# Two heads at once on row groups of the array for attention scores, and 32-column weights in the value product of 16-wide heads, in a twelve-layer decoder

## The chip, the cores and the metric

One core of a Trainium2 chip runs the whole program. The metric is the device time of one execution in microseconds; every figure of a stage comes from one profiled execution, the others from three runs.

## What is computed

The input is x, 8 batches of 256 tokens of 256 features in fp32, and a context of 8 x 256 x 192. Twelve layers each add to x what they compute from its layer norm. Nine of them are attention, and only these are touched:

```
x = x + attn(layernorm(x))        # layers 0 3 5 6 9
x = x + attn(layernorm(x), ctx)   # layers 1 4 7 10
q, k, v = h @ Wq, h_or_ctx @ Wk, h_or_ctx @ Wv      # (+ biases in 0, 1, 3, 6)
scores = q @ k.T * scale                            # per head
out = softmax(scores + mask) @ v @ Wo (+ bo)
```

| layer | heads x width | what is particular |
|---|---|---|
| 0 | 16 x 16 | window mask of 128 keys back, 4 key and value heads |
| 1 | 8 x 32 | keys and values from the context |
| 3 | 16 x 16 | norm inside, q and k normalized to length 1 |
| 4, 7 | 16 x 64 | context |
| 5 | 16 x 16 | only the 128 tokens of highest gate attend |
| 6 | 16 x 16 | |
| 9 | 16 x 64 | causal mask |
| 10 | 8 x 64 | context |

Layer 2 is a token mixer, 8 and 11 are mixtures of experts.

## The kernel before

Batches go in four pairs (the loop of L632), each pair of 512 tokens. `attention` builds every layer but has two inner schedules: the general one, and a direct one for layer 3 (`direct_tensor` and its fellows), which computes scores with keys on the partitions and so needs no transposes of the probabilities.

A pair begins with the preparation, an ordered list of small products (hT, q, k, v; in layer 3 qk and its transposes) that TensorE writes into eight PSUM banks in turn, and that ScalarE or VectorE, named for each step in the list, copies to SBUF (L678 on, L703 to L710 for queries on ScalarE, L924 to L931 on VectorE). Heads of 16, 32 or 64 features are packed, so that a chunk of 128 partitions holds `per` = 8, 4 or 2 heads. For the score product the keys stay packed, and each query chunk is copied `per` times: copy j is multiplied by column j of `hm`, which is the scale on the partitions of head j and zero elsewhere. A score matmul then runs over all 128 partitions, and the zeros drop the other heads.

Then come the steps, two heads each, 16 steps a pair (8 in layers 1 and 10) and a few more at the end. Step s holds, in this order on TensorE:

- scores of step s: for each of its two heads two matmuls (one for each half of the queries), each with 128 weight columns and 256 moving columns (128 keys in layer 5). In layers 0 and 9 a bf16 matmul with the identity first writes the mask into the bank (L811), and the first query half needs 128 keys. The two heads write to two PSUM banks, and two steps alternate between two pairs of banks;
- transposes of the probabilities of step s-1 (L831), eight, six with a mask;
- the out product when eight or sixteen heads are through (L840);
- the value product of step s-2 (L871), four matmuls, into bank 6. In 64- and 32-wide layers and in layer 3 (L493) the weights are V's 64 or 32 columns, and each head writes its own partitions. In layers 0, 5 and 6 (`wide`) V is spread into `Vm`, 128 columns a head with 16 of them filled and the rest zero, and all heads of a chunk add up in the bank;
- after the last head of a chunk, transposes of the reciprocal sums (L879).

`CS` is the number of steps that fill a chunk of 128 output partitions: 1 in the 64-wide layers, 2 in layer 1, 4 in the 16-wide ones. ScalarE makes in a step four exps with row sums (L726), the copy of one head's transposed probabilities (L735), and, at the end of a chunk, ob's copy (L743). VectorE makes the two maxima (L995), the other head's copy (L1002), and at the end of a chunk the reciprocals (L1008) and the product of ob with them (L1032). In the steps from NS-7 to NS-3 VectorE also makes the norm of the next pair. GpSimd spreads the reciprocals (L666). Semaphores count scores, maxima, probabilities, transposes and copies; TensorE's scores of step s wait for the probabilities of step s-2.

Before the pairs of a layer VectorE (L605) and GpSimd (L621) zero `Vm` in wide layers, and VectorE makes `hm` and `bqm`, the query bias times `hm` (L611 to L616).

One fp32 matmul is recorded as two instructions (passes). So a step of layer 6 has 8 passes of scores, 8 of transposes and 8 of values.

## Time and profile before

| | |
|---|---|
| median of 3 runs | 3962.49 us (3960.76 to 3962.72) |
| span of the profiled execution | 3959.3 us |
| TensorE busy | 3480.0 us, 88% |
| VectorE busy | 1860.7 us, 47% |
| ScalarE busy | 1487.1 us, 38% |
| GpSimd busy | 348.6 us, 9% |
| score matmuls of the general schedule (L815) | 3328 passes, 730.8 us |
| value matmuls of the general schedule (L871) | 3328 passes, 517.2 us |
| probability transposes (L831) | 2944, 409.9 us |

No time of its own is recorded for the profiled execution beside its span. Times of matmuls are from a model of their ends, so that neighbours overlap on paper; where a length matters it is taken from one start to the next. Four pairs of a layer look alike, and one is read for all.

### The profile page before, as it was taken

The numbers are of one execution on the slowest core, as the hardware profiler recorded it, in microseconds if no ns is written. First come the engines' busy times: TensorE is split into PE (matmuls) and PEld (weight loads), VectorE is DVE, ScalarE is ACT, GpSimd is POOL, SyncE is SP. The second block draws the span as 40 slices with busy tenths as digits, with TensorE's granted clock in tenths as the row PEclk, the third lists the DMA queues.
The fourth block names the chain that finished last, engine by engine and source line by source line (L and its number), as shares of the span: only waits on it lengthen the run. The fifth ranks groups of instructions, "written<-read, shape, count | busy, mean of one in ns | idle before, by whom it ended". The sixth has DMA issues, their size and how long they took to land. (4 is left out here: it accounts for less than half of the span.)

```text
span 3959.3 us, 50295 instructions
## 1 busy us (share of the span) xinstructions
PE 3480.0 (88%) x16860; PEld 2445.6 (62%) x16860; DVE 1860.7 (47%) x4553; ACT 1487.1 (38%) x4840; POOL 348.6 (9%) x734
## 2 busy tenths in 40 slices
PE   7999976888999996689999999989999999972994
PEld 6787654555566765568886667664566665651663
DVE  5655675444444545555554445515444553543001
ACT  4554533333334443345554434400234443430110
POOL 1000001000000100000000001000001100114003
PEclk9999987888999998899999999998999999995997
DMA  1000001000000000010000000040000000013112
GB/s 46 0 0 16 8 16 44 0 0 0 17 4 4 4 0 14 0 44 0 0 0 26 4 4 4 0 191 0 23 1 0 0 0 10 4 65 153 48 59 75
DMA packets 18573, 87.51 MB, mean 22 GB/s; under 512 B 2287, under 2 KB 10702, under 8 KB 15041
## 3 DMA queue, kind: packets, MB, share of 16 engines
q1 hardware_dynamic: 15424, 79.03, 5.3%
q0 software_dynamic: 3072, 7.50, 0.7%
q8 instruction: 42, 0.69, 0.1%
q14 instruction: 35, 0.28, 0.0%
HBM read 72.74 MB, written 14.68 MB: 22 GB/s over the span
## 5 line engine op out<-in xcount | busy, mean ns | idle before, releaser
L726 ACT ACTIVATE Pb<-ps,nm 128x256 f32<-128x256 f32 (+1 forms) x1664 | 726.8, 448 | 801.9 <-DVE nm L995 742.0
L815 PE MATMUL ps<-work 128*128 128x256 f32 (+1 forms) x3328 | 730.8, 356 | 0.9 <-ACT work L695 0.8
L995 DVE TENSOR_REDUCE nm<-ps 128x2 f32<-128x512 f32 (+1 forms) x896 | 548.6, 630 | 211.8 <-PE ps L815 206.7
L815 PEld LDWEIGHTS ps<-work 128*128 128x128 f32 x3328 | 563.0, 191 | 82.5 <-issue 8.7
L871 PE MATMUL ps<-PT,work 128*64 128x256 f32 (+4 forms) x3328 | 517.2, 363 | 2.0
L831 PE MATMUL ps<-ident,Pb 128*128 128x128 f32 x2944 | 409.9, 274 | 20.2 <-ACT PT L735 13.8
L871 PEld LDWEIGHTS ps<-PT,work 128*64 128x64 f32 (+2 forms) x3328 | 337.1, 155 | 101.2 <-issue 42.8
L831 PEld LDWEIGHTS ps<-ident,Pb 128*128 128x128 f32 x2944 | 347.5, 141 | 75.6 <-ACT Pb L726 25.5
L666 POOL COPY rexp<-rs 128x128 f32<-128x128 f32 x560 | 151.0, 298 | 2327.7 <-DVE rs L1008 2313.5
L778 PE MATMUL ps<-hT,arena 128*128 128x512 f32 (+1 forms) x576 | 276.8, 640 | 72.0 <-PEq L197 69.8
L726 ACT ACTIVATION_READ_ACCUMULATOR Pb<-ps,nm 128x1 f32 x1664 | 335.4, 202 | 0.0
L1032 DVE TENSOR_TENSOR work<-ob,ps 128x256 f32<-128x256 f32 (+1 forms) x288 | 119.2, 414 | 378.5 <-ACT ob L743 376.1
L1002 DVE COPY PT<-ps 128x512 f32<-128x512 f32 (+2 forms) x448 | 262.5, 586 | 16.1 <-PE ps L831 16.1
L840 PE MATMUL ps<-arena,work 128*128 128x256 f32 x1120 | 254.3, 381 | 2.3 <-DVE work L1032 2.3
L778 PEld LDWEIGHTS ps<-hT,arena 128*128 128x128 f32 x576 | 118.2, 210 | 217.2 <-issue 215.8
L735 ACT ACTIVATE PT<-ps 128x512 f32<-128x512 f32 (+2 forms) x448 | 236.1, 527 | 21.9 <-PE ps L831 21.9
L954 DVE COPY work<-ps 128x512 f32<-128x512 f32 x112 | 77.4, 691 | 323.1 <-PE ps L788 323.1
L840 PEld LDWEIGHTS ps<-arena,work 128*128 128x128 f32 x1120 | 207.8, 190 | 30.1 <-DVE work L1032 3.3
L709 ACT ACTIVATE work<-ps,hm 128x512 f32<-128x512 f32 (+1 forms) x176 | 102.0, 652 | 304.8 <-PE ps L778 280.3
L930 DVE TENSOR_SCALAR work<-ps,hm 128x512 f32<-128x512 f32 (+1 forms) x176 | 113.3, 697 | 168.6 <-PE ps L778 160.1
L781 PE MATMUL ps<-cT,arena 96*128 96x512 f32 x352 | 153.8, 592 | 0.0
L788 PE MATMUL ps<-arena,cT 96*128 96x512 f32 (+1 forms) x384 | 153.8, 557 | 0.0
(245 smaller groups left out, 3702.9 us busy)
## 6 DMA issues: line engine op xcount, KB each, us to landing
work<-moe SPq DMA_DIRECT2D x10, 2048.0 KB, 27.3
arena<-moe SPq DMA_DIRECT2D x6, 2048.0 KB, 14.4
arena<-w SPq DMA_DIRECT2D x2, 4224.0 KB, 13.2
cT<-ctxT SPq DMA_DIRECT2D x16, 384.0 KB, 3.4
arena<-w SPq DMA_DIRECT2D x1, 4096.0 KB, 13.5
xb<-work SPq DMA_DIRECT2D x2, 2048.0 KB, 9.1
Pb<-xb SPq DMA_DIRECT2D x8, 512.0 KB, 4.8
arena<-w SPq DMA_DIRECT2D x2, 1282.0 KB, 5.7
```

The costliest lines, as they stand in the source:

```text
L666: nc.gpsimd.tensor_copy(k.rexp[:, n % 2, q, :].rearrange("p (h d) -> p h d", d=L.dh), rs.unsqueeze(2).to_broadcast([P, L.per, L.dh])).then ...
L726: nc.scalar.activation(k.Pb[:, s % 2, m, 0:keys], k.ps[:, 2 * (s % 2) + j, q * S:q * S + keys], ACT.Exp, bias=k.nm[:, s, m:m + 1], accum_o ...
L735: nc.scalar.activation(seen(k.PT[:, u % 2, 1, :]), seen(k.ps[:, 5, :]), ACT.Copy).then_inc(k.pT_copied_a, 1)
L778: i = nc.tensor.matmul(out[:, 0:NT], wq[:, m, c * P:(c + 1) * P], k.hT[:, m, 0:NT], start=m == 0, stop=m == KD - 1)
L781: i = nc.tensor.matmul(out[:, 0:NT], wk[:, m, c * P:(c + 1) * P], kv_in[0:kr, m, 0:NT], start=m == 0, stop=m == KD - 1)
L788: i = nc.tensor.matmul(out[:, 0:w], kv_in[0:kr, m, t * P:(t + 1) * P], wv[:, m, c0:c0 + w], start=m == 0, stop=m == KD - 1)
L815: i = nc.tensor.matmul(bank[:, q * S:q * S + keys], k.QT[:, h, a * L.TB + q * P:a * L.TB + (q + 1) * P], KT[:, c, a * L.TB:a * L.TB + keys ...
L831: i = nc.tensor.transpose(k.ps[:, 4 + j, o:o + P], k.Pb[:, u % 2, 2 * j + qt, kt * P:(kt + 1) * P], k.ident[:])
L840: i = nc.tensor.matmul(k.ps[:, 7, q * D:(q + 1) * D], OT[:, c, o:o + P], wo[:, c, :], start=c == 0, stop=c == L.NC - 1)
L871: i = nc.tensor.matmul(out, v, k.PT[:, u % 2, j, kt * L.TB:(kt + 1) * L.TB - q0], start=start, stop=stop, skip_group_check=True)
L995: nc.vector.tensor_reduce(k.nm[:, s, 2 * j:2 * j + L.nt], src, AX.X, ALU.max, negate=True).then_inc(k.negmax_ready, 1)
L1002: nc.vector.tensor_copy(seen(k.PT[:, u % 2, 0, :]), seen(k.ps[:, 4, :])).then_inc(k.pT_copied_v, 1)
```

## The change

`Attn` gets an order of the heads within a chunk of 128 partitions (for 16-wide heads 0 2 4 6 1 3 5 7), a number of query copies `parts` (2 for 16-wide heads, 1 otherwise), and `place(h)`, which names for a head its chunk, its rows (32 of them for 16- and 32-wide heads, 64 for 64-wide) and its query copy. The score matmuls read only these rows of queries and keys. The two heads of a step always lie in different rows. The loops are turned, so that one query half of both heads follows the other, and with a mask both heads' masks come first. Query copies fall from 8, 4 or 2 a chunk to 2, 1 or 1; for 16-wide heads the two copies keep the even and the odd half of each 32 rows (`par`), for the others the copy is only scaled. In the wide layers a head's value weights are 32 columns, 16 filled and 16 zero, and its product goes to the 32 partitions of its place; two heads of successive steps add up there. `Vm` shrinks to a quarter and is zeroed by VectorE alone. The host permutes weight columns and rows for the new order. The number of passes stays as it was.

```diff
+        self.parts = 2 if dh == 16 else 1
+        self.order = [2 * g + j for j in range(2) for g in range(4)] if dh == 16 else list(range(self.per))
+        self.rows = max(dh, 32)
...
+    def place(self, h):
+
+        c, slot = h // self.per, self.order.index(h % self.per)
+        first = slot * self.dh // self.rows * self.rows
+        return c, slice(first, first + self.rows), c * self.parts + slot % self.parts
...
-        VM_V = L.nt * L.H * P // 2
-        Vm = W[:, V0:V0 + 2 * L.nt * L.H * P]
+        Vm = W[:, V0:V0 + 2 * L.nt * L.H * 32]
...
-                for j in range(2):
-                    h = 2 * g + j
-                    for kt in range(2):
+                for kt in range(2):
+                    for j in range(2):
+                        c, rows, qc = L.place(2 * g + j)
                         o = a * S + kt * P
-                        i = nc.tensor.matmul(k.ps[:, 2 * (s % 2) + j, kt * S:(kt + 1) * S], KT[:, h // L.per, o:o + P],
-                                             k.QT[:, h, a * S:(a + 1) * S], start=True, stop=True)
-                    i.then_inc(k.scores_ready, 1)
+                        i = nc.tensor.matmul(k.ps[:, 2 * (s % 2) + j, kt * S:(kt + 1) * S], KT[rows, c, o:o + P],
+                                             k.QT[rows, qc, a * S:(a + 1) * S], start=True, stop=True)
+                        if kt:
+                            i.then_inc(k.scores_ready, 1)
...
             if L.wide:
-                nc.vector.memset(Vm[:, 0:VM_V], 0.0)
+                nc.vector.memset(Vm, 0.0)
...
-            ind = k.ind[L.dh]
-            nc.vector.tensor_scalar(k.hm[:, 0:L.per], ind[:], L.scale, None, ALU.mult).then_inc(k.chain_v, 1)
+            if L.dh == 16:
+                nc.vector.tensor_scalar(k.hm[:, 0:2], k.par[:], L.scale, None, ALU.mult).then_inc(k.chain_v, 1)
+            else:
+                nc.vector.memset(k.hm[:, 0:1], L.scale).then_inc(k.chain_v, 1)
...
-            if L.wide:
-                nc.gpsimd.memset(Vm[:, VM_V:], 0.0)
...
                     elif kind in ("q", "qkT"):
-                        for j in range(L.per):
-                            h = c * L.per + j
+                        for j in range(L.parts):
+                            h = c * L.parts + j
...
-                        for j in range(2):
-                            h = 2 * g + j
-                            c = h // L.per
-                            bank = k.ps[:, 2 * (s % 2) + j, :]
-                            if masked:
-                                nc.tensor.matmul(bank, k.identb[:], k.mask[L.mask][:].rearrange("p q n -> p (q n)"),
+                        if masked:
+                            for j in range(2):
+                                nc.tensor.matmul(k.ps[:, 2 * (s % 2) + j, :], k.identb[:],
+                                                 k.mask[L.mask][:].rearrange("p q n -> p (q n)"),
                                                  start=True, stop=False, skip_group_check=True)
-                            for q in range(L.nt):
-                                keys = P * (q + 1) if masked else L.TB
+                        for q in range(L.nt):
+                            keys = P * (q + 1) if masked else L.TB
+                            for j in range(2):
+                                c, rows, qc = L.place(2 * g + j)
                                 i = nc.tensor.matmul(
-                                    bank[:, q * S:q * S + keys],
-                                    k.QT[:, h, a * L.TB + q * P:a * L.TB + (q + 1) * P],
-                                    KT[:, c, a * L.TB:a * L.TB + keys],
+                                    k.ps[:, 2 * (s % 2) + j, q * S:q * S + keys],
+                                    k.QT[rows, qc, a * L.TB + q * P:a * L.TB + (q + 1) * P],
+                                    KT[rows, c, a * L.TB:a * L.TB + keys],
                                     start=not masked, stop=True, skip_group_check=masked)
-                            i.then_inc(k.scores_ready, 1)
+                                if q == L.nt - 1:
+                                    i.then_inc(k.scores_ready, 1)
...
                                 if L.wide:
-                                    v = Vm[:, ((a * L.nt + kt) * L.H + h) * P:][:, 0:P]
-                                    out = k.ps[:, 6, q0:L.TB]
-                                    start, stop = first and j == 0 and kt == 0, last and j == 1 and kt == L.nt - 1
+                                    v = Vm[:, ((a * L.nt + kt) * L.H + h) * 32:][:, 0:32]
+                                    out = k.ps[L.place(h)[1], 6, q0:L.TB]
+                                    start, stop = g % 2 == 0 and kt == 0, g % 2 == 1 and kt == L.nt - 1
```

The query copies change alike on both engines. Also changed: the fill of `Vm` on VectorE (the same number of copies, other patterns), the pattern of GpSimd's L666 in wide layers, and a few small constants at the program's start.

## Rows read from the trace of the kernel before

**Rows 1.** The page: span, and busy time, share and instructions of each engine.

```profile
span 3959.3 us, 50295 instructions
...
PE 3480.0 (88%) x16860; PEld 2445.6 (62%) x16860; DVE 1860.7 (47%) x4553; ACT 1487.1 (38%) x4840; POOL 348.6 (9%) x734
```

**Rows 2.** Windows of layers 1, 3, 4, 5, 6; last PEclk, DMA share, GB/s.

```profile
347.00:380.00 33.00, 33.00 (x214) 24.94 (x213) 22.64 (x58) 20.80 (x76) 2.29 (x8) 1.00 0.00 1
...
663.00:713.00 50.00, 49.31 (x270) 31.95 (x268) 16.74 (x51) 20.58 (x35) 0.00 (x0) 0.99 0.00 1
1050.00:1120.00 70.00, 70.00 (x422) 53.60 (x421) 43.68 (x102) 39.92 (x150) 7.42 (x28) 1.00 0.00 1
1527.00:1553.00 26.00, 21.51 (x157) 18.28 (x156) 17.87 (x81) 14.81 (x78) 0.95 (x3) 1.00 0.01 1
1744.00:1810.00 66.00, 66.00 (x368) 58.63 (x367) 37.91 (x81) 37.81 (x141) 1.71 (x6) 1.00 0.00 1
```

**Rows 3.** Timeline of TensorE, layer 6: start, length, then what.

```profile
1772.51 1.04 PE L831 MATMUL ps<-ident,Pb 128*128 128x128 f32 x8
1773.38 1.89 PE L871 MATMUL ps<-PT,work 128*128 128x256 f32 x8
1775.12 1.89 PE L815 MATMUL ps<-work 128*128 128x256 f32 x8
1776.84 1.04 PE L831 MATMUL ps<-ident,Pb 128*128 128x128 f32 x8
```

**Rows 4.** Timeline of TensorE, layer 0.

```profile
42.48 0.38 PE L811 MATMUL ps<-mask_window,identb 128*128 128x512 bf16 x1
...
44.22 0.82 PE L831 MATMUL ps<-ident,Pb 128*128 128x128 f32 x6
44.88 1.47 PE L871 MATMUL ps<-PT,work 128*128 128x256 f32 x8
46.19 0.38 PE L811 MATMUL ps<-mask_window,identb 128*128 128x512 bf16 x1
```

**Rows 5.** Timeline of TensorE, layer 3.

```profile
668.24 1.06 PE L493 MATMUL ps<-PT,work 128*32 128x256 f32 x8
669.24 1.99 PE L458 MATMUL ps<-work 128*128 128x256 f32 x8
671.16 1.06 PE L493 MATMUL ps<-PT,work 128*32 128x256 f32 x8
```

**Rows 6.** Timeline of all engines, layer 4.

```profile
1077.09 1.09 PE L871 MATMUL ps<-PT,work 128*64 128x256 f32 x8
...
1078.11 0.44 PE L879 MATMUL ps<-ident,rexp 128*128 128x128 f32 x2
...
1079.45 0.69 DVE L995 TENSOR_REDUCE nm<-ps 128x2 f32<-128x512 f32 x1
...
1080.24 0.47 ACT L726 ACTIVATE Pb<-ps,nm 128x256 f32<-128x256 f32 x1 [1.30 <-DVE nm L995]
...
1082.05 0.61 ACT L735 ACTIVATE PT<-ps 128x512 f32<-128x512 f32 x1
...
1082.96 0.42 DVE L1032 TENSOR_TENSOR work<-ob,ps 128x256 f32<-128x256 f32 x1 [1.28 <-ACT ob L743]
```

**Rows 7.** Timeline of ScalarE, layer 10, first exps of two successive steps.

```profile
3323.12 0.47 ACT L726 ACTIVATE Pb<-ps,nm 128x256 f32<-128x256 f32 x1 [1.79 <-DVE nm L995]
...
3326.96 0.47 ACT L726 ACTIVATE Pb<-ps,nm 128x256 f32<-128x256 f32 x1 [1.15 <-DVE nm L995]
```

**Rows 8.** Timeline of ScalarE, preparation of layer 0.

```profile
24.16 5.47 ACT L706 ACTIVATE work<-ps,bqm,hm 128x512 f32<-128x512 f32 x8 [9.50 <-PE ps L778]
```

**Rows 9.** Groups of 14 to 31 us: busy, mean ns, idle before.

```profile
L811 PE MATMUL ps<-mask_window,identb 128*128 128x512 bf16 x1 | 0.4, 376 | 1.6 <-ACT work L692 1.6
```

**Rows 10.** Timeline of all engines, preparation of layer 3.

```profile
653.46 5.36 DVE L930 TENSOR_SCALAR work<-ps,hm 128x512 f32<-128x512 f32 x8 [2.12 <-PE ps L770]
...
659.47 3.78 PE L458 MATMUL ps<-work 128*128 128x256 f32 x8 [4.34 <-DVE work L922]
```

More of the change, by code:

```diff
@@ L117, in __init__ @@
         self.bqm = sb("bqm", [P, 16])
-        self.ind = {d: sb(f"ind{d}", [P, P // d]) for d in (16, 32, 64)}
+        self.ind = sb("ind", [P, 4, 2])
+        self.par = sb("par", [P, 2])
         self.Pb = sb("Pb", [P, 2, 4, S])
@@ L664, in _ @@
                     for q in range(L.nt):
-                        rs = k.rs[:, n * L.CS:(n + 1) * L.CS, :].rearrange("p s (j q) -> p (s j) q", j=2)[:, :, q]
-                        nc.gpsimd.tensor_copy(
-                            k.rexp[:, n % 2, q, :].rearrange("p (h d) -> p h d", d=L.dh),
-                            rs.unsqueeze(2).to_broadcast([P, L.per, L.dh])).then_inc(k.rexp_ready, 1)
+                        rs = k.rs[:, n * L.CS:(n + 1) * L.CS, :]
+                        if L.wide:
+                            rs = rs.rearrange("p s (j q) -> p j s q", j=2)[:, :, :, q]
+                            to = k.rexp[:, n % 2, q, :].rearrange("p (j s d) -> p j s d", j=2, d=L.dh)
+                            rs = rs.unsqueeze(3).to_broadcast([P, 2, L.CS, L.dh])
+                        else:
+                            rs = rs.rearrange("p s (j q) -> p (s j) q", j=2)[:, :, q]
+                            to = k.rexp[:, n % 2, q, :].rearrange("p (h d) -> p h d", d=L.dh)
+                            rs = rs.unsqueeze(2).to_broadcast([P, L.per, L.dh])
+                        nc.gpsimd.tensor_copy(to, rs).then_inc(k.rexp_ready, 1)
             @block.scalar
@@ L923, in _ @@
                     elif kind in ("q", "qkT"):
-                        for j in range(L.per):
-                            h = c * L.per + j
+                        for j in range(L.parts):
+                            h = c * L.parts + j
                             if kind == "q" and L.qkv_bias:
@@ L934, in _, with heads @@
                         t, c0, w = c
[L935 to L942 removed]
+                        tile = W[:, V0 + t * L.H * 32:V0 + (t + 1) * L.H * 32].rearrange(
+                            "p (m b j x) -> p m b j x", m=2 * L.nch, b=2, j=2)
+                        for b in range(2):
+                            to = tile[:, :, b, :, 16 * b:16 * b + 16]
+                            spread = [P, 2 * L.nch, 2, L.dh]
+                            def heads(x):
+                                if L.rep > 1:
+                                    return x.rearrange("p (m d) -> p m d", d=L.dh).unsqueeze(2).to_broadcast(spread)
+                                return x.rearrange("p (m b j d) -> p m b j d", b=2, j=2, d=L.dh)[:, :, b]
+                            mine = heads(src[:, 0:L.NV])
                             if L.qkv_bias:
[L944 to L945 removed]
+                                i = nc.vector.tensor_tensor(to, mine, heads(k.w(layer, "bv", A)), ALU.add)
                             else:
@@ L1584, in _copies, with _slots @@
     return np.broadcast_to(w, (w.shape[0], L.kvh, L.rep, L.dh)).reshape(w.shape[0], L.inner)
+def _slots(w, L):
+    if L.dh != 16:
+        return w
+    heads = [c * L.per + x for c in range(L.nch) for x in L.order]
+    return w.reshape(w.shape[0], L.H, L.dh)[:, heads].reshape(w.shape)
 def _cols(b):
@@ L1599, in _pack_attn @@
         w, b = a[n + "qkv_w"].T, a[n + "qkv_b"]
+        w, b = w.copy(), b.copy()
+        for first in (0, D):
+            w[:, first:first + D] = _slots(w[:, first:first + D], L)
+            b[first:first + D] = _slots(b[None, first:first + D], L)[0]
         wo = a[n + "out_w"].T.reshape(L.nch, 2, 4, L.dh, D).transpose(0, 2, 1, 3, 4).reshape(D, D)
@@ L1616, in _pack_attn @@
             bo = a[n + "bo"]
[L1617 to L1618 removed]
+    parts = [_rows(_slots(wq, L)), _rows(_slots(_copies(wk, L), L), L.kr),
+             _rows(wv, L.kr), _rows(_slots(wo.T, L).T if L.wide else wo)]
     if L.qkv_bias:
[L1620 removed]
+        parts += [_cols(_slots(bq[None], L)), _cols(_slots(_copies(bk, L), L)), _spread(bv)]
     if L.out_bias:
```

38 lines of the change are left out of this document (13 added, 25 removed).

## The prediction

> **What bounds the kernel now.** I read the page's first part first: TensorE is busy for 88% of the span and the next engine for 47% [rows 1], so the question is in which stretches TensorE sets the pace. The windows answer that by layer: in layers 1, 4 and 6 it is busy for the whole window, in layer 3 for 49.31 of 50 us, in layer 5 for 21.51 of 26 [rows 2]. The granted clock is 1.00 in all of them but layer 3 with 0.99, which is the 2.4 GHz level. Busy ends are modelled, though, so a window full of TensorE can still hide a loop of other engines; that needs the timelines.
>
> In layer 6 a step is four blocks: 8 passes of transposes take 0.87 us from start to start, 8 passes of the padded value product 1.74, 8 passes of scores 1.72, with nothing between them [rows 3]. One fp32 matmul is two passes, and a pass of 256 columns takes 0.216 us. The step is 4.33 us and TensorE's alone. Layer 0 is the same with masks: 3.71 us from block to block, of it 1.74 for masks and scores, 0.66 for six transposes, 1.31 for values [rows 4]. Layer 3 has no transposes: values 1.00 us, scores 1.92, step 2.92 [rows 5]. Its value product already has 32-column weights, and that block shows what a column group is worth: 8 passes in 1.00 us, where one after another they would take 1.73. So the two heads' passes run side by side, four slots of 0.216 (0.86), and a round trip in and out of that mode costs 1.00 + 1.92 - 0.86 - 1.73 = 0.33 us.
>
> In layer 4 the timeline shows a second limit. The exps of a step start at 1080.24, the ScalarE copy of PT at 1082.05, ob's copy 0.48 later, VectorE's product (L1032) at 1082.96; then comes the next maximum, at most the product's own 0.42 later, and from one maximum to the exps it frees is 0.79 (1079.45 to 1080.24) [rows 6]. Added: 1.81 + 0.48 + 0.43 + 0.42 + 0.79 = 3.93 us at most, a loop through ScalarE and VectorE against a step of 3.99. Layer 10 shows it bare: its exps start 3.84 apart, after an idle 1.15 that the maximum ends [rows 7]; I take 3.85. So 64-wide layers have 0.14 us a step to give and not more.
>
> **The change, part by part.** All per pair of batches, four pairs a layer.
>
> Scores on row groups. The program keeps every pass, but two heads now sit in different rows of the array. By the nearest row, the column groups [rows 5, 6], four slots replace eight: -0.86 a step where keys are 256. What no row shows is the switch between row groups and whole-array work. From below I take nothing, from above the dear half of the measured round trip, about 0.2. The way from columns to row groups replaces the one from columns to whole, no change; from row groups to transposes is new, and I take 0.15 (about half of the round trip's 0.33), because the array changes its division there as it does between columns and whole. The Trainium skill, "TensorEngine Tiling (Array Packing)", Key Properties, says that a change of tiling mode drains TensorE. By that rule zero is out for the new switch; the 0.33 of layer 3 agrees with it [rows 5].
>
> No wait is added and no transfer moved. The first head's scores are whole after four slots as before, the second's 0.86 sooner, so VectorE's second maximum follows its first without a gap.
>
> Layer 3: 2.92 - 0.86 = 2.06, no new switch, since scores follow values directly. 14 full steps save 12.0; the steps with r and the first one give back 0.65.
>
> Layer 6: scores -0.86, values in 32-column weights -0.86, column round trip +0.33, row switch +0.15: 4.33 to 3.08, -1.25. 13 steps give 16.2; the value blocks behind the last scores +1.6, r and out steps and the start -0.7: 17 a pair, 68.
>
> Layer 0: masks stay whole (0.43), then a switch (0.15), scores 0.65 where they took 1.30, switch 0.15, values 0.66 for 1.31, round trip 0.33: 3.71 to 3.02, -0.69. 13 steps 9.0, tail and start +0.7.
>
> Fewer query copies. In layer 0 the first mask waits 1.6 us for ScalarE [rows 9], whose eight copies took 5.47 us, 0.68 each [rows 8]; six fewer are 4.1, so the wait goes whole and the value product's end is next: 1.7. In layer 3 VectorE makes eight in 5.36 and the first score waits 4.34 [rows 10]; six fewer are 4.0 on each engine, but the transposes before them and the copies left stay, so I count 3.4. Together: layer 0 11.4 a pair, 45.6; layer 3 14.7, 59. The end of layer 3 is norm work of VectorE and gains nothing. In the other layers copies lie beside TensorE's products [rows 2] and I count nothing; the cover is those products, and where it ended a copy would cost 0.68.
>
> Layers 4 and 7: TensorE's step falls from 3.99 to 3.99 - 0.86 + 0.15 + 0.16 (out of columns by way of the r transposes) = 3.44, and the loop of 3.85 takes over. Six steps give 0.14 each; the later ones, which carry the next pair's norm on VectorE, sit on the loop already. Shorter out product entry +0.5, start -0.4: 1 a pair, 4 a layer. Layers 9 and 10 are on the loop: 0 and -1. Layer 1 has ob and product only every second step, so its loop is lighter: at most 8 x 0.5 = 4, at least 0 as in layer 10, because VectorE's norm fills most of its eight steps; I take 2, 8 in all.
>
> Layer 5 (128 keys) waits for its chain from score to value product [rows 2]; the chain gets two switches and loses four slots of 0.109: between -6 and +6, I take 2 us slower.
>
> GpSimd's zeroing of Vm and the constants: at nothing. VectorE's own zeroing of the same size and the layer's norm stay beside it; if that cover were gone, the few us of one fill per wide layer would show. Host-side weight order costs no device time, POOL's rexp copies keep their count.
>
> Sum: 45.6 + 8 + 59 + 4 + 4 - 2 + 68 + 0 - 1 = 185.6. The span 3959.3 [rows 1] becomes 3773.7; the median of the runs, 3962.49, lies 3.2 above the span, which I keep: **3777 us**.
>
> **Rivals.** *Strict order* (0.17). In the score blocks the program issues both passes of one head, then both of the other. If the next head may start only when the second pass before it has started, four slots become five: 0.216 x 52 steps in layers 3 and 6, less in layer 0 (0.109 and 0.216 mixed), about 35 to 38: **3813**. Serial loads of 128 columns would cost nearly the same. Against it: column groups, issued four and four, took 1.02 from 1077.09 to 1078.11 [rows 6], four slots. The Trainium skill, "TensorE: Matmul & The Clock Gate", Part 3, The mechanism, has matmuls strictly in program order in start and end. By it the column blocks should take seven slots, 1.51; the measured 1.02 does not agree, so the chance stays low.
>
> *The loop binds more widely* (0.08): in layers 0 and 6 the four steps a pair with ob and product take 3.85 instead of 3.0 to 3.1: 2 x 16 x 0.8 = 25, **3802**. For it: one such step per four cannot run ahead by more than two buffers. Against: layer 6 has the loop at a quarter of the steps only.
>
> *Turns* (0.07), the other side: row groups do not run side by side at all, each pass starts 0.216 after the one before, and every score block still pays its switches, 0.35 a step with the way in. Then layers 4 and 7 lose 16 each, 9 loses 16, 1 loses 8, 10 and 5 lose 4 each (64), while values in columns and shorter preparation keep 24 in layer 6, 8 in layer 0, 11 in layer 3 (43): +21, **3983**, slower by 0.5%. It decides from the point where the second head starts over 0.1 us after the first. For it: no row of this trace has two row groups. Against it: the column groups do.
>
> *The clock* (0.03): with half the array idle the granted clock falls to 1.2 GHz in layers 0, 3 and 6, which doubles some 340 us of TensorE work: **4300**. Against: 0.99 in layer 3 and 1.00 in layer 5, which is idle for a sixth [rows 2].
>
> *Nothing left* (0.02): gains of TensorE given back to waits elsewhere so that the sum is within 0.2%, 8 us, about what a measurement of this kernel can tell from no change.
>
> **Numbers.** My own case has 0.63. Its low end has the row switches at nothing (52 steps in layer 6 with 0.15 and 52 in layer 0 with 0.3: 23), layer 3's wait gone whole (4), layer 1 at its bound (8) and layer 5 at its bound (8): 43 lower, 3734. Its high end joins strict order (36), switches at 0.2 in 104 steps (5), layer 5 at its other bound (4) and nothing from layers 1, 4 and 7 (16): 61 higher, 3838. Both lesser rivals lie inside; 0.12 is outside, all on the slow side. Faster by over 0.2%: 0.63 + 0.17 + 0.08 = 0.88; within 0.02; slower 0.10.
>
> **What would show it.** In layer 6 a score block of 8 passes from start to start near 1.0 us and a step of 3.0 to 3.1; in layer 3 a step near 2.06 and the first score's wait near 1; in layer 0 no wait for ScalarE before the first mask. In layer 4 exps 3.85 apart with TensorE idle about 0.4 a step. The forecast is wrong if a score block takes over 1.2 us, if exps in layer 6 wait for maxima, if layer 4's step passes 3.99, or if a clock below 0.9 stands in the windows of layers 0, 3 or 6.

## The result and the profile after

The changed kernel takes 3867.96 us in the median of 4 runs (3864.74 to 3869.87), the kernel before 3961.72 (4 runs). The ratio is 0.9763, 95% interval 0.9749 to 0.9776: 2.4% faster. The forecast was 3777 us with a range of 3734 to 3838. The direction was right, the size twice too large, and the measured time lies above the range.

The page of the kernel after, its first lines (busy time by engine and the granted clock in 40 slices); they answer to [rows 1]:

```profile
span 3868.1 us, 49901 instructions
...
PE 3321.1 (86%) x16800; PEld 1979.3 (51%) x16860; DVE 1724.6 (45%) x4389; ACT 1382.7 (36%) x4676; POOL 333.3 (9%) x728
...
PEclk9999985688999996579999999999999999985997
```

Two dips stand in the clock's line, slices 7 to 8 and 16 to 18. In the windows below the last three figures are the granted clock (PEclk), the DMA share and GB/s. Whole layers as windows show where they lie, first the kernel before, layers 3 and 5 from their first score to the first score of the next attention layer:

```profile
659.50:1054.10 394.60, 329.99 (x1433) 207.15 (x1434) 164.54 (x420) 125.50 (x228) 26.66 (x31) 0.88 0.01 4
...
1527.30:1744.50 217.20, 156.30 (x904) 126.11 (x905) 124.94 (x512) 86.20 (x386) 12.59 (x18) 0.86 0.05 20
```

and the same windows of the kernel after, with one in the middle of cold steps of layer 3 (at 1.2 GHz), one of warm ones (at 2.4), and two at the beginning of layer 5:

```profile
615.50:993.10 377.60, 320.86 (x1434) 172.29 (x1434) 150.29 (x398) 105.92 (x206) 26.44 (x31) 0.76 0.01 4
...
1463.20:1713.30 250.10, 203.82 (x907) 119.50 (x906) 113.64 (x488) 77.24 (x362) 7.32 (x17) 0.58 0.04 17
...
620.00:640.00 20.00, 20.00 (x81) 9.58 (x78) 0.35 (x1) 6.35 (x12) 0.00 (x0) 0.50 0.00 1
820.00:840.00 20.00, 20.00 (x150) 10.75 (x150) 5.78 (x10) 10.75 (x20) 0.00 (x0) 1.00 0.00 0
1463.20:1466.70 3.50, 2.76 (x25) 1.77 (x24) 2.28 (x10) 2.28 (x13) 0.00 (x0) 1.00 0.00 0
1466.70:1495.20 28.50, 27.98 (x135) 14.72 (x133) 15.46 (x69) 12.61 (x66) 0.95 (x3) 0.50 0.00 1
```

In layer 3 the clock fell from 0.88 to 0.76 on average, in layer 5 from 0.86 to 0.58. The third row is the telling one: TensorE busy for all of 20 us, and granted half its clock throughout. The last two begin with layer 5's first score: its clock is up for the first 3.5 us of the steps and down for the rest of them. "Not granted" below is the window's length times one minus this share: 394.6 x 0.12 = 47 us before and 377.6 x 0.24 = 91 after in layer 3, 30 and 105 in layer 5.

By layer, in the same manner (the difference of first scores in the two traces; the first line adds the 2.1 us by which layer 0's first mask comes earlier):

| from the first score of | before | after | change | forecast |
|---|---|---|---|---|
| 0 | 316.4 | 278.4 | -40.1 | -45.6 |
| 1 (with the mixer, layer 2) | 312.2 | 308.3 | -3.9 | -8 |
| 3 | 394.6 | 377.6 | -17.0 | -59 |
| 4 | 473.2 | 470.1 | -3.1 | -4 |
| 5 | 217.2 | 250.1 | +32.9 | +2 |
| 6 | 388.6 | 324.9 | -63.7 | -68 |
| 7 (with layer 8) | 714.2 | 716.3 | +2.1 | -4 |
| 9 | 453.7 | 457.0 | +3.3 | 0 |
| 10 to the end | 658.3 | 656.6 | -1.7 | +1 |
| sum | | | -91.2 | -185.6 |

Of the 94 us that are missing, 42 are in layer 3, 31 in layer 5 and 21 in small parts over the other layers. The mechanism that the change is made for works as forecast. Layer 6 on TensorE, the lines that answer to [rows 3]:

```profile
1743.69 1.13 PE L832 MATMUL ps<-work 32*128 32x256 f32 x8
1744.75 1.09 PE L849 MATMUL ps<-ident,Pb 128*128 128x128 f32 x8
1745.77 1.06 PE L889 MATMUL ps<-PT,work 128*32 128x256 f32 x8
1746.77 1.13 PE L832 MATMUL ps<-work 32*128 32x256 f32 x8
```

Eight score passes take 1.06 us from start to start where they took 1.72, the value product 1.00 for 1.74, and the step 3.08, which is the number of the forecast. Layer 3 has two speeds. The timeline of TensorE in its first pair, and then in its third:

```profile
624.98 2.08 PE L468 MATMUL ps<-work 32*128 32x256 f32 x8
626.99 1.93 PE L504 MATMUL ps<-PT,work 128*32 128x256 f32 x8
628.85 2.08 PE L468 MATMUL ps<-work 32*128 32x256 f32 x8
...
839.62 1.13 PE L468 MATMUL ps<-work 32*128 32x256 f32 x8
840.68 1.06 PE L504 MATMUL ps<-PT,work 128*32 128x256 f32 x8
841.67 1.13 PE L468 MATMUL ps<-work 32*128 32x256 f32 x8
```

A step takes 3.87 us in the first and 2.06 in the third, with the same instructions. The whole first pair takes 102.7 us from first score to first score, the second 97.5, the third 78.1; before they took 94 each. The granted clock was 0.50 at the first score of the first and second pair and 1.00 at that of the third and fourth. In the first two it came back 55.8 and 45.3 us behind the first score. In layer 5 a step settles at 1.92 us in all four pairs, where most took 1.1 to 1.5 before.

The loop through ScalarE and VectorE is there too. Layer 4 after the change, all engines, which answers to [rows 6]:

```profile
1009.46 0.40 ACT L760 ACTIVATE ob<-ps 128x256 f32<-128x256 f32 x1
1009.89 0.42 DVE L1053 TENSOR_TENSOR work<-ob,ps 128x256 f32<-128x256 f32 x1 [1.54 <-ACT ob L760]
1010.23 1.28 DVE L1016 TENSOR_REDUCE nm<-ps 128x2 f32<-128x512 f32 x2
...
1011.01 0.47 ACT L743 ACTIVATE Pb<-ps,nm 128x256 f32<-128x256 f32 x1 [1.15 <-DVE nm L1016]
...
1014.85 0.47 ACT L743 ACTIVATE Pb<-ps,nm 128x256 f32<-128x256 f32 x1 [1.15 <-DVE nm L1016]
```

ob's copy, the product 0.43 behind it, the maxima 0.34 behind that, the exps 0.78 behind those, and the next exps 3.84 after these. TensorE's own step is now 3.48.

### The profile page after: what moved, and what is told of

The parts are those of the page before. It is cut to its first block and busy times, and to the rows that moved or that the text cites. A ratio compares the mean times of both kernels' runs of the same rounds, so it can differ in the third digit from the quotient of the medians.

```text
span 3868.1 us, 49901 instructions
## 1 busy us (share of the span) xinstructions
PE 3321.1 (86%) x16800; PEld 1979.3 (51%) x16860; DVE 1724.6 (45%) x4389; ACT 1382.7 (36%) x4676; POOL 333.3 (9%) x728
## 5 line engine op out<-in xcount | busy, mean ns | idle before, releaser
L1016 DVE TENSOR_REDUCE nm<-ps 128x2 f32<-128x512 f32 (+1 forms) x896 | 523.0, 627 | 143.5 <-PE ps L832 140.4
L849 PE MATMUL ps<-ident,Pb 128*128 128x128 f32 x2944 | 475.2, 290 | 110.9 <-ACT PT L752 52.2
L849 PEld LDWEIGHTS ps<-ident,Pb 128*128 128x128 f32 x2944 | 318.8, 144 | 296.4 <-ACT Pb L743 168.6
L832 PE MATMUL ps<-work 64*128 64x256 f32 (+3 forms) x3328 | 447.5, 390 | 0.0
L889 PE MATMUL ps<-PT,work 128*64 128x256 f32 (+3 forms) x3328 | 427.3, 377 | 2.0
L795 PE MATMUL ps<-hT,arena 128*128 128x512 f32 (+1 forms) x576 | 289.4, 664 | 69.8 <-PEq L207 67.6
L832 PEld LDWEIGHTS ps<-work 64*128 64x128 f32 (+1 forms) x3328 | 271.6, 193 | 147.1 <-issue 87.3
L889 PEld LDWEIGHTS ps<-PT,work 128*64 128x64 f32 (+1 forms) x3328 | 192.2, 126 | 151.0 <-issue 85.7
L726 ACT ACTIVATE work<-ps,hm 128x512 f32<-128x512 f32 (+1 forms) x72 | 46.9, 663 | 333.5 <-PE ps L795 308.9
L760 ACT ACTIVATE ob<-ps 128x256 f32<-128x256 f32 (+1 forms) x288 | 113.0, 392 | 79.9 <-PE ps L889 79.9
```

Of the source, the lines that this page charges most:

```text
L795: i = nc.tensor.matmul(out[:, 0:NT], wq[:, m, c * P:(c + 1) * P], k.hT[:, m, 0:NT], start=m == 0, stop=m == KD - 1)
L832: i = nc.tensor.matmul(k.ps[:, 2 * (s % 2) + j, q * S:q * S + keys], k.QT[rows, qc, a * L.TB + q * P:a * L.TB + (q + 1) * P], KT[rows, c, ...
L849: i = nc.tensor.transpose(k.ps[:, 4 + j, o:o + P], k.Pb[:, u % 2, 2 * j + qt, kt * P:(kt + 1) * P], k.ident[:])
L889: i = nc.tensor.matmul(out, v, k.PT[:, u % 2, j, kt * L.TB:(kt + 1) * L.TB - q0], start=start, stop=stop, skip_group_check=True)
L1016: nc.vector.tensor_reduce(k.nm[:, s, 2 * j:2 * j + L.nt], src, AX.X, ALU.max, negate=True).then_inc(k.negmax_ready, 1)
```

## The experiments

Theory A: passes that use only some rows or columns of the array, with little whole-array work between them, keep the granted clock at 1.2 GHz where it is low, and let it fall in layer 5. Rival B: the low clock only follows from waits, or from the mode switches. Theory L, for the small gains in the 64-wide layers: the loop above. All ratios below are to the kernel before in the same set of runs.

### Layer 5's parts undone one at a time

First its scores on whole rows again (`Attn` gets a flag `whole` for one layer), and with them the eight query copies of a chunk:

```diff
-        self.parts = 2 if dh == 16 else 1
+        self.whole = name in ('L1_ffn',)
+        self.parts = self.per if self.whole else 2 if dh == 16 else 1
...
+    def score_rows(self, h):
+        return slice(0, P) if self.whole else self.place(h)[1]
```

> Layer 5 alone gets its old score product back: 128 rows, eight query copies a chunk; its value product stays on 32 columns, all else as in the changed kernel (3868 us; layer 5 there 250.1 us with 105.8 us of clock not granted, before the change 217.2 and 30.7). Theory A: in layer 5 the passes on parts of the array keep the granted clock at 1.2 GHz, and the score passes on row groups are enough for that. Then with whole scores the clock comes back, layer 5 takes about 220 and the program about 3838. If the 32-column values are enough by themselves, the layer stays near 250. Rival B: the clock is not the cause but follows from waits; the steps are long because of the array's mode switches in the chain. Then taking two of three switches away gives only about 0.3 us for each of 64 steps, 20 us, and the granted clock in the steps stays near 0.5.

Measured: 3822.2 us (3811.9 to 3832.1), ratio 0.9654 (0.9629 to 0.9679). Layer 5 as a window:

```profile
1438.60:1655.20 216.60, 160.11 (x906) 110.38 (x906) 119.93 (x506) 82.56 (x380) 7.33 (x17) 0.84 0.05 20
```

216.6 us at a mean of 0.84: the layer is where it was before the change, with its 32-column values kept. That is 33.5 us, and rival B, by which the clock would have stayed near 0.5, is out for this layer. The program gained 46, more than the layer: in this profiled run layer 3, whose code is untouched, took 348.6 us and not 377.6, because three of its four pairs and not two began at 2.4 GHz. The runs stand in two groups, near 3813 and 3831.

Then its value weights padded to 128 columns, with the scores left on row groups:

```diff
-                                    v = Vm[:, ((a * L.nt + kt) * L.H + h) * 32:][:, 0:32]
-                                    out = k.ps[L.place(h)[1], 6, q0:L.TB]
+                                    v = Vm[:, ((a * L.nt + kt) * L.H + h) * L.cols:][:, 0:L.cols]
+                                    out = k.ps[:, 6, q0:L.TB] if L.pad else k.ps[L.place(h)[1], 6, q0:L.TB]
```

> Layer 5 alone gets its padded value weights back (128 columns, 112 of them zero, all heads of a chunk adding up); its scores stay on row groups. Theory A, scores are enough for the low clock: layer 5 stays near 250 us and the program near 3868. Theory A in the form that all three blocks count together: the padded values lift the work of a step, the clock comes back for part of the layer, 220 to 240 us. Rival B: one switch round trip fewer, 0.3 us for 64 steps, about 20 us less at a clock that stays near 0.5.

Measured: 3865.4 us (3858.4 to 3871.6), ratio 0.9751 (0.9734 to 0.9767). Layer 5:

```profile
1470.50:1707.60 237.10, 181.53 (x905) 137.31 (x904) 113.45 (x502) 78.01 (x362) 7.32 (x17) 0.74 0.05 18
```

237.1 us at 0.74, between the two. Steps of 2.20 and of 1.24 stand side by side in one pair. So not the scores alone but the share of whole-array work in a step counts; rival B had the clock stay near 0.5.

### Layer 3's scores whole

The same flag for `L1_attn`. With whole scores come the eight query copies and the wait of 4.34 us ahead of the first score, so the preparation is that of the kernel before.

> Layer 3 alone gets its old score product back (128 rows, eight query copies a chunk), everything else as changed. In the changed kernel layer 3 takes 377.5 us, with 91.1 us of clock not granted, and the first two pairs run their steps at 3.87 us instead of 2.06. Theory A: whole scores let the clock rise within some 20 us of the first step in every pair, as before the change: steps of 2.92, about 46 us not granted, layer 3 near 394 us as before the change, the program near 3885. Rival B: the cold stretches come from the preparation's waits, which the change altered; whole scores leave pairs 1 and 2 cold through their steps, each 20 to 25 us longer than before, so layer 3 over 430.

Measured: 3889.6 us (3888.7 to 3892.0), ratio 0.9818 (0.9802 to 0.9835). Layer 3 in whole, and the first steps and later ones of its first pair:

```profile
618.80:1013.30 394.50, 329.51 (x1434) 206.97 (x1434) 161.85 (x416) 116.62 (x224) 26.47 (x31) 0.89 0.01 4
619.00:632.00 13.00, 13.00 (x59) 8.88 (x60) 0.00 (x0) 4.45 (x8) 0.00 (x0) 0.84 0.00 0
640.00:665.00 25.00, 25.00 (x138) 16.40 (x138) 11.32 (x33) 8.58 (x16) 0.00 (x0) 1.00 0.00 1
```

394.5 us, as before the change, and the clock is at 1.00 within the first steps. All four pairs still entered their steps at 0.50, and the clock came up 4.3 to 5.9 us behind the first score. So it did in the kernel before and in the run c1_before_late below: twelve entries with whole scores, all at 0.50, all up within 6.1 us. With row-group scores ten pairs entered at 0.50 in the profiled runs (two in the changed kernel, one, two and three in a1, a2 and a4, two in b2), and none came up within 45 us. Whole scores beside the same 32-column values bring the clock up; row-group scores beside them do not. Rival B expected cold pairs to stay cold in spite of whole scores, and is out. The four runs lie within 3.3 us, since no pair stays cold.

### Whole-array work in layer 3's wait

```diff
                         if c == 0:
+                            for _ in range(5):
+                                nc.tensor.matmul(out, k.ident[:], wq[:, 0, :], start=True, stop=True)
                             pe.wait_ge(k.sel_ready, TT)
```

> The changed kernel with five more fp32 matmuls of 128x128 by 512 columns in layer 3's preparation, ahead of the wait for the normalized q and k, where TensorE idles for 9.4 us. They write a bank that the transposes behind them overwrite, so nothing of the result depends on them. Theory A: work on the whole array right before the steps brings the clock up, and once up it stays up through steps on row and column groups, as it does in pairs 3 and 4 and in layer 6. Then all four pairs run at steps of 2.06, layer 3 falls from 377.5 to about 330 to 340, and the program to about 3828. Rival B': whether a pair is warm does not hang on the work before it; then the time stays at 3868 or grows by up to 4 times the 4 us by which the added work may outlast the wait, 3870 to 3885.

Measured: four runs at 3891.2, 3889.7, 3865.6 and 3821.5 us, the widest scatter of all kernels here. The expectation failed. In the profiled run (3891.2) only one of four pairs was warm. TensorE's timeline at the first:

```profile
602.64 4.46 PE L786 MATMUL ps<-arena,ident 128*128 128x512 f32 x10
612.15 3.68 PE L789 MATMUL ps<-ident,work 128*128 128x128 f32 x16 [5.06 <-DVE work L1001]
616.61 3.78 PE L468 MATMUL ps<-work 32*128 32x256 f32 x16 [0.78 <-DVE work L942]
```

and windows over the added work, over the transposes behind the wait, and over the steps:

```profile
602.60:607.10 4.50, 4.49 (x11) 1.72 (x10) 3.04 (x7) 2.47 (x10) 0.80 (x2) 1.00 0.00 0
611.00:616.60 5.60, 3.68 (x16) 3.28 (x16) 3.19 (x5) 1.86 (x3) 0.00 (x0) 0.50 0.00 0
617.00:672.00 55.00, 55.00 (x216) 26.94 (x214) 11.14 (x33) 15.09 (x28) 0.00 (x0) 0.50 0.00 1
```

The added passes ran at 1.00, 5.06 us of idling followed, and the clock was low when the steps began; 55 us of full work at 1.2 GHz came of it. The edit had moved the idle time but not closed it. So it was made again with ten matmuls (`range(10)`):

> As the run with five added matmuls in layer 3's preparation, but ten of them, some 8.9 us at 2.4 GHz where TensorE idles for 9.4. With five, TensorE stood idle for 5.1 us after them, and the granted clock then fell for just the stretch in which three of four pairs began their steps; such a pair stayed at 1.2 GHz for 13 steps. Theory A: with the wait filled the clock is up at the first step of every pair and stays: four pairs of 75 to 78 us (the last with the layer behind it near 99), layer 3 about 330, the program about 3820, with runs within 10 us of each other. Rival B': the clock at the first step does not hang on the work before it; pairs stay cold in one or more of four cases, the runs scatter over 20 to 70 us as before.

Measured: 3830.4 us (3828.6 to 3836.3), ratio 0.9672 (0.9656 to 0.9688), a scatter of 8 us. Timeline of TensorE, and windows over the preparation and over the second pair's beginning:

```profile
599.31 8.75 PE L786 MATMUL ps<-arena,ident 128*128 128x512 f32 x20
608.82 1.97 PE L789 MATMUL ps<-ident,work 128*128 128x128 f32 x16 [0.76 <-DVE work L1001]
```

```profile
599.00:612.00 13.00, 11.03 (x39) 5.61 (x37) 9.93 (x22) 4.36 (x13) 3.35 (x8) 1.00 0.00 0
...
612.00:956.80 344.80, 313.01 (x1492) 167.57 (x1492) 149.76 (x398) 105.38 (x206) 26.51 (x31) 0.87 0.01 5
687.40:714.00 26.60, 26.59 (x116) 13.28 (x116) 3.18 (x6) 7.98 (x15) 0.00 (x0) 0.55 0.00 0
```

With the idle time ahead of the transposes cut to 0.76 us every pair began at 2.4 GHz, the transposes took 1.97 us for 3.68, and layer 3 fell to 344.8 us. In two of four pairs the clock still fell, 2.2 and 2.4 us behind the first score, and stayed down for 24 us, six steps of 3.87. TensorE did not wait there: it was busy for 26.59 of 26.60 us.

### Whole-array work inside layer 3's steps

```diff
                 if s >= 2:
                     pe.wait_ge(k.probs_ready, 2 * (s - 1))
+                for j in range(2):
+                    nc.tensor.matmul(k.ps[:, 2 * (s % 2) + j, 0:S], k.ident[:], wq[:, 0, 0:S], start=True, stop=True)
```

> The changed kernel with two more fp32 matmuls of 128 rows, 128 columns and 256 moving columns in each step of layer 3, ahead of the scores and into the banks that the scores then overwrite: four passes, 0.86 us at 2.4 GHz. The row groups, the 32-column values and their mode switches all stay. Theory A: what keeps the clock down is too little work on the whole array, so a pair that begins at 1.2 GHz rises to 2.4 within some 25 us as before the change; warm steps of 2.06 + 0.86 + about 0.2 = 3.1, layer 3 near 400 us with about 45 us not granted, against 377.5 and 91.1. Rival B'': row-group passes or their switches as such hold the clock down; then cold pairs stay cold through 13 steps of about 5.8 and layer 3 goes beyond 430.

Measured: 3887.5 us (two runs), ratio 0.9813 (0.9793 to 0.9832). Layer 3:

```profile
617.50:1006.20 388.70, 335.66 (x1687) 192.62 (x1686) 150.34 (x398) 106.13 (x206) 26.47 (x31) 0.92 0.01 4
```

0.92 in the mean, 31 us not granted where it was 91, and full steps of 3.12 in all four pairs. That looks like the rise that theory A expects, but the run did not put the question. In all four pairs the clock was back at 1.00 2.1 to 2.3 us before the first score, and so before the first added pass. The run shows that warm steps stay warm, which the third and fourth pair of the changed kernel show without added passes; no cold entry met the dose. Nor did the passes pay: layer 3 took 388.7 us in place of 377.6.

Other traces have what this run left open. Steps of layer 6 hold row-group scores, 32-column values, every switch, and eight whole-array transposes. In the changed kernel its third pair fell to 1.2 GHz 3.0 us behind the first score, and came back after 6.8 us (1859.2 to 1866.0) and stayed:

```profile
1861.15 2.07 PE L832 MATMUL ps<-work 32*128 32x256 f32 x8
1863.15 1.97 PE L849 MATMUL ps<-ident,Pb 128*128 128x128 f32 x8
1865.05 1.53 PE L889 MATMUL ps<-PT,work 128*32 128x256 f32 x8
1866.51 1.13 PE L832 MATMUL ps<-work 32*128 32x256 f32 x8
```

And within layer 3's own steps, some whole-array passes come now and then: four for the row sums (L478) and eight for the out product (L488). The eight traces with cold row-group steps have 14 such stretches, and every one ended during these passes or within 2.9 us behind them. The first pair of the changed kernel, where the clock rose at 671.4:

```profile
665.80 3.78 PE L488 MATMUL ps<-arena,work 128*128 128x256 f32 x8
...
671.37 1.13 PE L468 MATMUL ps<-work 32*128 32x256 f32 x8
```

Not every such group raised it (the one at 656.06 did not). So neither row groups nor switches as such hold the clock down, and theory A stands, on these rows and on the two layers whose scores were made whole again.

### The late product

```diff
+                    if pending is not None:
+                        normed_out(pending)
+                        pending = None
...
-                        nc.vector.tensor_tensor(OT[:, c, a * L.TB:(a + 1) * L.TB], k.ob[:, n % 2, 0:L.TB],
-                                                k.ps[:, 7, 0:L.TB], ALU.mult).then_inc(k.av_normed, 1)
+                        if late(s):
+                            pending = u // L.CS
+                        else:
+                            normed_out(u // L.CS)
```

`late(s)` holds for 64-wide heads, except where the next step has an out product or no scores; the product then runs in step s + 1, behind its maxima.

> The changed kernel with VectorE's product of ob and the spread reciprocals (64-wide layers only) moved behind the maxima of the next step, so that it no longer stands in the loop from exp to exp. In the changed kernel's layers 4 and 7 four steps a pair start 3.84 apart where TensorE's work allows 3.48, in layer 9 four at 3.52 where it allows 3.27, and exps in layer 10 come 3.84 apart. Theory L, the loop through ScalarE and VectorE sets those steps: they fall to 3.5 or to ScalarE's own work of 2.7 to 3.5; four to six steps by 0.36 plus what waits behind them, 2 to 4 us a pair, 30 to 50 us in 16 pairs. Rival M: those steps carry the next pair's norm on VectorE and are limited by VectorE's whole work, then the order does not matter and the program stays within 8 us of 3868.

Measured: 3787.7 us (3780.8 to 3792.1), ratio 0.9555 (0.9539 to 0.9571): 80 us less than the changed kernel, beyond the 30 to 50 expected. The timeline of all engines in layer 4:

```profile
1025.34 1.29 DVE L1027 TENSOR_REDUCE nm<-ps 128x2 f32<-128x512 f32 x2 [0.54 <-PE ps L832]
1026.13 0.47 ACT L743 ACTIVATE Pb<-ps,nm 128x256 f32<-128x256 f32 x1 [0.79 <-DVE nm L1027]
...
1026.55 0.41 DVE L1014 TENSOR_TENSOR work<-ob,ps 128x256 f32<-128x256 f32 x1
```

The maxima now wait for TensorE's scores (0.54) and no longer for the product, which runs after them. The full steps of layers 4 and 7 come at 3.48 from the fourth on, the stretch with the out product at 10.39 us for 11.68, and a pair takes 116.3 us for 123.4. Layer 10 falls from 65.3 to 61.0 us a pair. Of the 77.8 us between the two traces, 76.5 lie in the stretches that begin with layers 4, 7, 9 and 10. Layers 4 and 7 also lose the small clock dips between pairs that the changed kernel had.

The same edit on the kernel before:

> The kernel before the change with nothing but VectorE's product moved behind the next step's maxima in the 64-wide layers. With row groups that move brought 80 us. Theory L: it is worth something only where TensorE has become shorter than the loop; here TensorE's step of 3.99 in layers 4 and 7 is longer than the loop of 3.85, so the move is worth little there, about 1 us a pair at most at the out product, some 2 us a pair in layer 10, whose steps of 4.49 are on the loop: 5 to 20 us, the program at 3942 to 3957. Rival N: the loop had cost the same before the change, and the late product would have brought 60 to 80 us without row groups, the program at 3880 to 3900.

Measured: 3950.5 us (3948.0 to 3952.0), ratio 0.9970 (0.9959 to 0.9981). 11.6 us without row groups, 80 with them. Layers 4 and 7 take 122.4 us a pair with the late product alone, 123.4 with row groups alone, 116.3 with both. So the loop hid what row groups give these layers, as theory L has it.

### Together

Layer 5's scores whole, ten matmuls in layer 3's wait, the late product in the 64-wide layers:

> Three parts together: layer 5's scores whole with its narrow values kept, the ten added matmuls in layer 3's wait, and VectorE's late product in the 64-wide layers. If theories A and L both hold the parts add: 3868 - 33 (layer 5) - 45 (layer 3) - 30 = about 3760. If only A holds, 3785 to 3795. If the clock in layer 3 stays a matter of luck, 3800 to 3840 with a wide scatter.

Measured: 3716.9 us (3707.0 to 3722.5), ratio 0.9380 (0.9361 to 0.9398), better than expected, since the late product gave more. One of layer 3's four pairs fell cold 2.3 us behind its first score. Two versions built on it. The first adds two whole-array matmuls to each of steps 1 and 2 of layer 3:

```diff
+                if s in (1, 2):
+                    for j in range(2):
+                        nc.tensor.matmul(k.ps[:, 2 * (s % 2) + j, 0:S], k.ident[:], wq[:, 0, 0:S], start=True, stop=True)
```

> The best version so far (3717 us) with two added whole-array matmuls in each of steps 1 and 2 of layer 3, ahead of the scores. There the granted clock still fell 2 us after the first scores in one pair of four (two of four without the other parts), for six steps of 3.87 in place of 2.06, some 10 us each. Theory A: the first steps' waits and narrow passes leave the whole array too little work just there; with the added passes the clock stays up in all four pairs: layer 3 from 335 to about 328 to 332, since each pair pays up to 2 us for them, and less scatter from run to run; the program at 3708 to 3715. Rival: it falls as often as before, and the program is at 3717 to 3727.

Measured: 3708.6 us (3707.0 to 3709.9), ratio 0.9359 (0.9344 to 0.9375). Layer 3:

```profile
615.40:946.60 331.20, 299.92 (x1526) 162.53 (x1526) 150.14 (x398) 105.80 (x206) 26.46 (x31) 0.94 0.02 5
```

No pair fell cold, plain steps took 2.06 in all four, and the scatter of the runs fell from 15 us to 3. The second takes the late product to layers 0, 1 and 6 (`return not L.selected and ...` in `late`):

> The best version so far (3717 us) with the late product in layers 0, 1 and 6 too. Layer 1 (32-wide, product every second step) still has steps of 3.9 and 4.9 between steps of 3.1 to 3.4, which its loop may set; layers 0 and 6 have one product in four steps, and their steps of 2.98 and 3.08 look like TensorE's own. If the loop sets layer 1: 2 to 5 us a pair there and nothing in 0 and 6, the program at 3697 to 3709. If VectorE's norm of the next pair sets these steps: within 4 us of 3717.

Measured: 3709.9 us (3696.0 to 3717.3), ratio 0.9359 (0.9334 to 0.9383). Layer 1's pairs fell from 48.3 to 45.2 us where the clock stayed up, and the out-product steps of layers 0 and 6 from 5.43 and 5.75 to 4.71 and 4.81. The medians of these two versions lie 7 to 8 us below that of the version they build on, but the ratios' intervals overlap with its own, so neither is shown to be faster as a whole program. All of it in one:

> Layer 5's scores whole, ten added matmuls in layer 3's wait and two in each of its steps 1 and 2, and the late product in all layers of the general schedule but 5. The early matmuls made 3717 into 3709 and took the scatter away; the late product in layer 1 took 3 us a pair and about 0.7 at the out products of layers 0 and 6. If they add: 3709 - 9 to 12 (layer 1, three pairs that do not fall cold) - 5 (layers 0 and 6) = 3690 to 3697. If a cold stretch at layer 1's or 6's start comes more often with the shorter steps, 3700 to 3708.

Measured: 3702.9 us (5 runs, 3699.1 to 3707.9), ratio 0.9350 (0.9338 to 0.9363). That is 165 us, 4.3%, below the changed kernel. It is 6 us above the range for parts that simply add, and inside the other range of the expectation, 3700 to 3708. Against c2_best_early the profiled run is 3.3 us shorter in layer 0, 6.8 in layer 1 with the mixer (9 to 12 were expected of layer 1), 2.4 in layer 6 and 3.8 in layer 5, and 6.2 longer in layers 7 to 9; what took those 6 us was followed only so far that one pair of layer 7 takes 118.0 in place of 116.3. By its median it is the fastest version of this study.

## Why the prediction was wrong

**Concurrency and switches: right.** Steps of 3.08 in layer 6 (forecast 3.08), 2.98 in layer 0 (3.02), 2.06 in layer 3 at 2.4 GHz (2.06), 3.48 in layer 4 where TensorE sets them (3.44). Four slots replaced eight. The row switch, bounded by 0 and 0.2 and taken at 0.15, came to about 0.20: 1744.75 - 1743.69 = 1.06 less 0.86. The loop did not bind more widely: steps that end a chunk take 3.24 us in layer 0 and 3.45 in layer 6, not 3.85. The strict order of the rival did not show: it would have needed five slots, 1.08 us and the switches on top. That rule of the Trainium skill ("TensorE: Matmul & The Clock Gate", Part 3, The mechanism), taken pass by pass, does not agree with this trace either. For the row groups, whose matmuls the new loop issues in turn, it holds if it is taken matmul by matmul: the second head starts 6 to 7 ns behind the first, twice a step. For the column groups, issued four passes and four, it fails in both readings.

**The clock: wrong, and this is the step that failed.** The forecast gave it a chance of 0.03, as an all or nothing over layers 0, 3 and 6, and dismissed it by the 0.99 of layer 3 and the 1.00 of layer 5 in [rows 2]. Neither row could carry that. Layer 3's window begins 3.5 us behind the first score, and the 23 us ahead of it, the preparation and these 3.5 us, have a clock of 0.65. Layer 5's window holds passes of 128 rows and 128 columns alone, so it says nothing of narrow ones:

```profile
640.00:663.00 23.00, 9.22 (x34) 7.55 (x33) 15.34 (x32) 8.42 (x20) 3.35 (x8) 0.65 0.00 1
```

Two questions had to be asked of the change. What will warm a cold clock once the last whole-array passes are gone? Before the change, too, layer 3 entered its steps at 1.2 GHz in all four pairs, and its whole-array scores brought the clock up within 6 us. And what keeps a warm clock warm? Layer 5 entered its steps at 2.4 GHz in all eight pairs; before the change it stayed there but for 3.4 us in the third pair, after it the clock fell 3.3 to 3.7 us behind each first score. Layer 3 was forecast at -59 and came at -17; the clock not granted grew by 91 - 47 = 44 us, 40 of it in the steps, against the missing 42. Layer 5 was bounded by -6 and +6 and came at +33, all of it undone by whole scores. In layers 0 and 6, also named by the rival, the clock stays at 0.97 and 0.98: their steps hold six or eight whole-array transposes. So the rival was right in kind, for two of layer 3's four pairs and for layer 5, which it did not name, and wrong for layers 0 and 6. The forecast's own sign of being wrong, a clock below 0.9 in layer 3, is there with 0.76. The rival's 4300 us is also a slip of its sum: 340 us on top of the forecast's 3777 are 4117.

**The loop in the 64-wide layers: right, and mis-sized on the sum's edges.** Layers 4 and 7 were forecast at -4 each and came at -3.1 and +2.1, layer 9 at 0 and came at +3.3. The steps behind the loop did as forecast; but the last transposes of a pair now wait for copies (0.51 and 0.69 us in layer 4), the clock dips at the start of the next preparation, and its query products take 15.7 us in place of 14.0 (first before, then after):

```profile
1135.54 14.00 PE L778 MATMUL ps<-hT,arena 128*128 128x512 f32 x32 [2.12 <-PEq L197]
...
1073.40 15.70 PE L795 MATMUL ps<-hT,arena 128*128 128x512 f32 x32 [2.11 <-PEq L207]
```

**Preparation: the waits went as forecast, the gain only in part.** Layer 3's first score waits 0.78 us for 4.34 (forecast about 1), and layer 0's first mask comes 2.1 us earlier (forecast 1.7). But from the last score of a pair to the first of the next layer 0 takes 21.4 to 21.9 us, and took 21.5 in two of three cases before. Its wait for ScalarE is gone and its first products run 1.7 us longer, at the low clock (before, then after):

```profile
97.94 3.70 PE L778 MATMUL ps<-hT,arena 128*128 128x512 f32 x8 [2.14 <-PEq L197]
108.45 0.38 PE L811 MATMUL ps<-mask_window,identb 128*128 128x512 bf16 x1 [1.64 <-ACT work L692]
...
87.21 5.40 PE L795 MATMUL ps<-hT,arena 128*128 128x512 f32 x8 [2.58 <-PEq L207]
```

Three such stretches, where one stood before, are 3.4 of the 5.5 us that layer 0 misses. Layer 3's preparation gained 1.7 us a pair of the 3.4 counted: TensorE idles 3.0 less and is busy 1.3 longer.

**The other-side rival,** turns, would have shown score blocks of over 1.7 us; they take 1.06.

What is not settled is what decides, pair by pair, whether layer 3 begins its steps warm in the changed kernel: with the same instructions in that layer two of four pairs did, and three in a1_l5_scores_whole. In the changed kernel's two warm pairs the clock came back 1.0 and 0.6 us before the first score, at the end of the transposes that close the preparation; in the cold ones it did not. With the wait ahead of these transposes filled, all 20 pairs of five profiled runs began warm. Of twelve such pairs without added passes in steps 1 and 2, four fell cold some 2 us later; of eight with them none did. The exact condition was not measured.

## What to carry to other kernels

When work is packed onto parts of the array, price the clock together with the slots: find in the trace which passes raise the clock after each idle stretch and which keep it up, and check that they are still there. Look for this at the entry of each stretch; a window that begins where the steps already run warm hides it. A stretch that is 100% busy can run at half speed for tens of microseconds, and only the granted clock shows it. And when the bound engine gets shorter, walk the next loop first (here copy, product, maxima, exps): one product moved behind the maxima was worth 12 us before the change and 80 after it.

## What was not expected of the hardware

With row-group scores and 32-column values and next to no whole-array passes, TensorE was granted 0.50 of its clock over 55 us in which it never idled; in the changed kernel the same instructions that began at 1.00 stayed there. Cold steps came back to 2.4 GHz within 6.1 us where their scores were whole, after 6.8 us in a pair of layer 6 with row-group scores beside eight whole-array transposes a step, and in layer 3's row-group steps only during the few whole-array passes among them or within 2.9 us behind them, after up to 56 us. Five matmuls fewer in a wait of 9.4 us decided between 3830 us in every run and anything from 3821 to 3891.
